# Attention outputs stored as 256 compact rows, block-by-block waits and SyncE weight loads in the second stage, and a constant row lead through two head quads

**Profiler page.** How to read it: one execution, slowest core, us unless ns; L and a number is a source line. 1 busy time by engine, 2 the same in 40 slices (tenths; PEclk the granted TensorE clock), 3 DMA queues, 4 the chain that set the end, 5 groups by cost and what they waited for, 6 DMA issues and landing times. The chain is left out here.

```text
span 2979.8 us, 40005 instructions
## 1 busy us (share of the span) xinstructions
PE 2835.2 (95%) x15584; PEld 1505.2 (51%) x15584; DVE 1954.5 (66%) x3608; ACT 1302.7 (44%) x2545; POOL 95.5 (3%) x122
## 2 busy tenths in 40 slices
PE   8949999999999989999999999799999998999998
PEld 4423333333333323333333333577778777888887
DVE  7979999887777679999877774533333334334333
ACT  0005666677777746666777776211111111110110
POOL 0030200011000020000000000000000000000000
PEclk9969999999999989999999999899999999999999
DMA  5541350017000080000001000422222123111100
GB/s 152 164 97 35 53 76 5 5 17 88 5 8 5 13 111 9 5 5 5 1 5 38 27 9 23 132 69 71 72 72 72 51 95 132 44 42 63 64 15 22
DMA packets 101529, 147.32 MB, mean 49 GB/s; under 512 B 30608, under 2 KB 68112, under 8 KB 97648
## 3 DMA queue, kind: packets, MB, share of 16 engines
q1 hardware_dynamic: 81824, 107.13, 11.5%
q0 software_dynamic: 5472, 23.34, 6.2%
q10 hardware_dynamic: 14064, 14.56, 1.7%
HBM read 93.74 MB, written 51.25 MB: 49 GB/s over the span
## 5 line engine op out<-in xcount | busy, mean ns | idle before, releaser
L528 DVE TENSOR_REDUCE at_segmax<-at_row 128x1 f32<-128x512 f32 (+3 forms) x2304 | 1329.2, 638 | 257.3 <-PE at_row L451 191.5
L592 ACT ACTIVATE at_probs<-at_key 128x512 f32<-128x512 f32 (+3 forms) x2304 | 1136.8, 567 | 552.6 <-PE at_key L467 374.2
L451 PE MATMUL at_row<-fr_k_stack,fr_q_stack 96*128 96x512 bf16 (+3 forms) x1152 | 397.9, 376 | 33.4 <-POOL at_values L364 28.5
L467 PE MATMUL at_key<-fr_q_stack,fr_k_stack 99*128 99x512 bf16 (+3 forms) x1152 | 416.9, 365 | 11.3 <-DMA fr_q_stack<-maxima 10.6
L451 PE MATMUL at_row<-at_k_stack,at_q_stack 96*128 96x512 bf16 (+3 forms) x1152 | 413.7, 364 | 0.6 <-DVE at_segmax L528 0.4
L467 PE MATMUL at_key<-at_q_stack,at_k_stack 99*128 99x512 bf16 (+3 forms) x1152 | 395.3, 364 | 8.1 <-ACT at_probs L592 7.2
L486 PE MATMUL at_o<-at_probs,fr_values 128*32 128x512 f32 (+3 forms) x2304 | 288.3, 573 | 0.0
L486 PE MATMUL at_o<-at_probs,at_values 128*32 128x512 f32 (+3 forms) x2304 | 287.0, 571 | 0.0
L451 PEld LDWEIGHTS at_row<-fr_k_stack,fr_q_stack 96*128 96x128 bf16 x1152 | 111.0, 99 | 305.2 <-DVE at_segmax L528 198.5
L451 PEld LDWEIGHTS at_row<-at_k_stack,at_q_stack 96*128 96x128 bf16 x1152 | 111.9, 97 | 290.6 <-DVE at_segmax L528 209.9
L891 PE MATMUL wi_f<-wi_h_h,wi_h1w_h 128*128 128x512 f32 x512 | 206.1, 402 | 22.1 <-DVE wi_h_l L960 22.1
(11 more groups left out here) (126 smaller groups left out, 2776.7 us busy)
## 6 DMA issues: line engine op xcount, KB each, us to landing
hidden<-wi_h SPq DMA_DIRECT2D x64, 256.0 KB, 2.0
outputs<-at_outs SPq DMA_DIRECT2D x32, 256.0 KB, 2.0
fr_o<-outputs SPq DMA_DIRECT2D x8, 1024.0 KB, 7.8
fr_recip<-denominators SPq DMA_DIRECT2D x32, 256.0 KB, 5.2
na_h2f<-hidden SPq DMA_DIRECT2D x8, 1024.0 KB, 7.8
q_parts<-pr_parts SPq DMA_DIRECT2D x48, 128.0 KB, 1.9
k_parts<-pr_parts SPq DMA_DIRECT2D x48, 128.0 KB, 2.2
at_q_stack<-q_parts POOLq DMA_DIRECT2D x48, 128.0 KB, 23.4
```

The lines of the kernel that those rows point to most:

```text
L451: last = nc.tensor.matmul(bank[:, 0:w], qst[u][0:SROWS, c, h, i * P:(i + 1) * P], kst[u][0:SROWS, h, s * CH:s * CH + w], start=True, stop= ...
L467: last = nc.tensor.matmul(bank[:, q0:CH], kst[u][0:SROWS + PARTS, h, j * P:(j + 1) * P], qst[u][0:SROWS + PARTS, c, h, q0:CH], start=True, ...
L528: nc.vector.tensor_reduce(segmax[:, n % 2, h * TPC + i, s:s + 1], row_ps[r % RING_R][:, 0:w], op=ALU.max, axis=AX.X).then_inc(rows_taken, 1)
L592: nc.scalar.activation(probs[:, g % RING_P, h, q0:CH], key_ps[m % RING_K][:, q0:CH], ACT.Exp).then_inc(probs_ready, 1)
```

**Starting point.**

- measured time, median of 3: 2985.21 us
- profiled execution: time / span: 2981.59 us / 2979.8 us
- mean granted TensorE clock: 0.976
- TensorE matmul busy: 2835.2 us (95%)
- VectorE busy: 1954.5 us (66%)
- ScalarE busy: 1302.7 us (44%)
- GpSimd busy: 95.5 us (3%)
- mean DMA throughput: 49 GB/s

**Reference program.**

```
# x: (1, 4096, 256) f32, 16 heads of 16, D_HID = 1024
q, k = rope(heads(x @ Wq.T + bq)), rope(heads(x @ Wk.T + bk)); v = heads(x @ Wv.T + bv)
att = softmax(where(tril, q @ k.T / 4, -inf)); y = merge_heads(att @ v)
x1 = layernorm(x + y @ Wo.T + bo)
h = silu(tlin(x1, w1, s1)) * tlin(x1, w2, s2)      # 256 -> 1024, tlin(x, w, s) = (x @ w.T) * s
h = gelu(tlin(h, h1, hs1)); h = gelu(tlin(h, h2, hs2))   # 1024 -> 1024, exact gelu
out = layernorm(x1 + tlin(h, w3, s3))              # 1024 -> 256
```

**Modification.** Six things are done. (1) Each block's output is stored as four pieces of 17 rows into a compact array with 16 output rows and one denominator row for each head; the projection reads two full blocks of 128 rows instead of four, the weights Wo come in one load with rows permuted to match, and the zero fill is gone. Reciprocals of the denominators are spread by eight small loads for each chunk instead of four broadcasts, and VectorE scales two blocks instead of four. (2) In the first of each chunk's eight h1 products, TensorE waits for each of the eight moving blocks when it comes to it, not for all at its start. (3) The eight loads of h1 are issued by SyncE at the start of `widen`, not by ScalarE; the load of the next chunk's outputs stands behind the second of them. (4) VectorE inverts the next chunk's denominators ahead of the fifth gated pair instead of ahead of the first. (5) In quads 1 and 2 the row lead is held at the size of the largest block; in quads 0 and 3 the formula gives what it gave. (6) Counts of waits follow.

```diff
@@ -272,7 +272,10 @@
             if (j, h) == (0, 0):
                 start = key_cols
             rise = size[n + 1] if n + 1 < NQUAD * NCH else 0
-            goal = min(total, start + size[n] + SLACK + (key_cols - start) * rise // size[n])
+            lead = size[n] + (key_cols - start) * (rise - size[n]) // size[n]
+            if blocks[n][0] not in (0, NQUAD - 1):
+                lead = max(size)
+            goal = min(total, key_cols + lead + SLACK)
             while r < len(rows) and (row_cols < goal or rows[r][1] == TURN):
                 m, i, _, s = rows[r]
                 row_cols += 0 if i == TURN else row_width(blocks[m][1], i, s)
...
@@ -400,7 +403,8 @@
             def store_out(n):
                 quad, c = blocks[n]
                 sp.wait_ge(out_taken, n + 1)
-                sp.dma_start(o_d[c, quad, :, :], outs[:, n % 2, :]).then_inc(out_stored[n % 2], 16)
+                for h in range(QUAD):
+                    sp.dma_start(o_d[c, :, quad * QUAD + h, :], outs[32 * h:32 * h + VW, n % 2, :]).then_inc(out_stored[n % 2], 16)
 
             load_first(0)
             sp.dma_start(ident32[:, :], io["ident"]).then_inc(consts_loaded, 16)
...
@@ -421,16 +425,15 @@
                     n = out_after[g]
                     store_out(n)
                     if n == prep_block:
-                        sp.wait_ge(prep.filled, 1)
                         prep.load_consts(sp)
                     if n == prep_block + 1:
-                        sp.wait_ge(out_stored[prep_block % 2], 16 * (prep_block // 2 + 1))
+                        sp.wait_ge(out_stored[prep_block % 2], 16 * QUAD * (prep_block // 2 + 1))
                         prep.load(sp, 0)
                 if g == rows_done:
                     prep.spread(sp, 0)
             prep.store_x1(sp, 0)
             for i in range(2):
-                sp.wait_ge(out_stored[i], 16 * (NB // 2))
+                sp.wait_ge(out_stored[i], 16 * QUAD * (NB // 2))
 
         @block.tensor
         def _(pe):
...
@@ -620,11 +623,11 @@
         self.w2 = [place(f"w2_{a}", (2 + k) * W, [P, DH, F], F32R) for k, a in enumerate("hl")]
         self.w_raw = [place("w1_raw", W, [P, DH, F]), place("w2_raw", 3 * W, [P, DH, F])]
         at = 4 * W
-        self.o = place("o", at, [P, 2, NQUAD, CH])
-        self.x = place("x", at + 2 * NQUAD * CH, [P, 2, TPC, D])
-        self.recip = place("recip", at + 2 * NQUAD * CH + 2 * TPC * D, [P, NQUAD, CH])
+        self.o = place("o", at, [P, 2, DH, CH])
+        self.x = place("x", at + 2 * DH * CH, [P, 2, TPC, D])
+        self.recip = place("recip", at + 2 * DH * CH + 2 * TPC * D, [P, CH])
         self.x1 = place("x1", 2 * STACK, [P, TPC, D])
-        self.wo = place("wo", 2 * STACK + TPC * D, [P, NQUAD, D])
+        self.wo = place("wo", 2 * STACK + TPC * D, [P, DH, D])
 
         self.h2w_high = place("h2w_h", 0, [P, FK, F], F32R)
         self.h2w_raw = place("h2w_raw", FK * F, [P, FK, F])
...
@@ -692,10 +695,8 @@
 
     def fill(self, pool):
         front = self.front
-        self.nc.gpsimd.memset(front.wo[:, :, :], 0.0).then_inc(self.filled, 1)
+        self.nc.gpsimd.memset(front.power[:, :], -0.5).then_inc(self.filled, 1)
         pool.wait_ge(self.filled, 1)
-        self.nc.gpsimd.memset(front.power[:, :], -0.5).then_inc(self.filled, 1)
-        pool.wait_ge(self.filled, 2)
 
     def load_consts(self, queue):
         front, io = self.front, self.io
...
@@ -704,32 +705,31 @@
         queue.dma_start(front.bo[:, :], io["bo"].partition_broadcast(P)).then_inc(self.consts_loaded, 16)
         for dst, src in ((front.s1, "s1"), (front.s2, "s2"), (front.hs, "hs1")):
             queue.dma_start(dst[:, :], io[src]).then_inc(self.consts_loaded, 16)
-        for h in range(QUAD):
-            queue.dma_start(front.wo[32 * h:32 * h + HD, :, :],
-                            io["WoT"].rearrange("(q h d) o -> h d q o", q=NQUAD, d=HD)[h]).then_inc(self.consts_loaded, 16)
-
-    CONSTS = 16 * (4 + QUAD)
+        queue.dma_start(front.wo[:, :, :], io["WoT"].rearrange("(a p) o -> p a o", p=P)).then_inc(self.consts_loaded, 16)
+
+    CONSTS = 16 * 5
+    COPIES = P // HEADS
 
     def load(self, queue, n):
 
         u, c = n % 2, NCH - 1 - n
-        queue.dma_start(self.den[:, u, :], self.o_d[c].rearrange("q (h e) t -> q h e t", e=32)[:, :, HD, :]
-                        .rearrange("q h (a b) -> q h a b", b=HEADS * CH // P)).then_inc(self.den_loaded[u], 16)
-        queue.dma_start(self.front.o[:, u, :, :], self.o_d[c].rearrange("q p t -> p q t")).then_inc(self.o_loaded[u], 16)
+        queue.dma_start(self.den[:, u, :], self.o_d[c, HD].rearrange("h (a b) -> (h a) b", b=HEADS * CH // P)
+                        ).then_inc(self.den_loaded[u], 16)
+        queue.dma_start(self.front.o[:, u, :, :], self.o_d[c, 0:HD].rearrange("(a e) h t -> (e h) a t", a=DH)
+                        ).then_inc(self.o_loaded[u], 16)
         queue.dma_start(self.front.x[:, u, :, :], self.io["x"].rearrange("(n i p) d -> n p i d", i=TPC, p=P)[c]
                         ).then_inc(self.x_loaded[u], 16)
 
     def spread(self, queue, n):
 
         queue.wait_ge(self.den_ready, n + 1)
-        queue.dma_start(self.den_d[n].rearrange("q h (a b) -> (q h a) b", b=HEADS * CH // P), self.den[:, n % 2, :]
+        queue.dma_start(self.den_d[n].rearrange("h (a b) -> (h a) b", b=HEADS * CH // P), self.den[:, n % 2, :]
                         ).then_inc(self.den_stored, 16)
         queue.wait_ge(self.den_stored, 16 * (n + 1))
         if n > 0:
-            queue.wait_ge(self.y_ready, NQUAD * n)
-        for h in range(QUAD):
-            queue.dma_start(self.front.recip[32 * h:32 * h + 32, :, :], self.den_d[n, :, h, :].partition_broadcast(32)
-                            ).then_inc(self.recip_loaded, 16)
+            queue.wait_ge(self.y_ready, DH * n)
+        for e in range(self.COPIES):
+            queue.dma_start(self.front.recip[HEADS * e:HEADS * (e + 1), :], self.den_d[n]).then_inc(self.recip_loaded, 16)
 
     def store_x1(self, queue, n):
         queue.wait_ge(self.x1_ready, TPC * (n + 1))
...
@@ -743,10 +743,10 @@
     def project(self, pe, n, i, bank):
 
         tile = slice(i * P, (i + 1) * P)
-        pe.wait_ge(self.y_ready, NQUAD * (n + 1))
-        for q in range(NQUAD):
-            last = self.nc.tensor.matmul(bank[:, (i % 2) * D:(i % 2 + 1) * D], self.front.o[:, n % 2, q, tile],
-                                         self.front.wo[:, q, :], start=(q == 0), stop=(q == NQUAD - 1))
+        pe.wait_ge(self.y_ready, DH * (n + 1))
+        for a in range(DH):
+            last = self.nc.tensor.matmul(bank[:, (i % 2) * D:(i % 2 + 1) * D], self.front.o[:, n % 2, a, tile],
+                                         self.front.wo[:, a, :], start=(a == 0), stop=(a == DH - 1))
         if i % 2:
             last.then_inc(self.proj_ready, 1)
...
@@ -765,10 +765,10 @@
     def scale(self, dve, n):
 
         dve.wait_ge(self.o_loaded[n % 2], 16 * (n // 2 + 1))
-        dve.wait_ge(self.recip_loaded, 16 * QUAD * (n + 1))
+        dve.wait_ge(self.recip_loaded, 16 * self.COPIES * (n + 1))
         o = self.front.o
-        for q in range(NQUAD):
-            self.nc.vector.tensor_tensor(o[:, n % 2, q, :], o[:, n % 2, q, :], self.front.recip[:, q, :], ALU.mult
+        for a in range(DH):
+            self.nc.vector.tensor_tensor(o[:, n % 2, a, :], o[:, n % 2, a, :], self.front.recip[:, :], ALU.mult
                                          ).then_inc(self.y_ready, 1)
 
     NORM = 4
...
@@ -857,7 +857,11 @@
 
         @block.sync
         def _(sp):
-            prep.load(sp, 1)
+            for k in range(FK):
+                sp.dma_start(h1w_raw[:, :, k * P:(k + 1) * P],
+                             io["h1T"].rearrange("(c p) f -> p c f", p=P)[:, :, k * P:(k + 1) * P]).then_inc(h1w_loaded[k], 16)
+                if k == 1:
+                    prep.load(sp, 1)
             for n in range(NCH):
                 if n + 1 < NCH:
                     prep.spread(sp, n + 1)
...
@@ -883,10 +887,12 @@
 
         @block.tensor
         def _(pe):
-            def product(bank, w, moving, count, cols):
+            def product(bank, w, moving, count, cols, made=None, before=0):
 
                 m = 0
                 for c in range(count):
+                    if made is not None:
+                        pe.wait_ge(made, before + c + 1)
                     for a, b in ((0, 0), (0, 1), (1, 0)):
                         last = nc.tensor.matmul(bank[:, :], w[a][:, c, cols], moving(b, c),
                                                 start=(m == 0), stop=(m == 3 * count - 1))
...
@@ -911,21 +917,17 @@
                             prep.project(pe, n + 1, i, pb[i // 2])
                     if n + 1 < NCH and k == 7:
                         prep.turn(pe, n + 1, pb)
-                    if k == 0:
-                        pe.wait_ge(h1_ready, FK * (n + 1))
                     if n == 0:
                         pe.wait_ge(h1w_split, 2 * (k + 1))
```

(20 more changed lines are left out.)

**Forecast.** The prediction took TensorE, its matmuls busy for 95% of the span, to bound the kernel. Gains of 28 + 21 + 10 + 12 + 8 = 79 us gave 2906 us, 8 in 10 between 2890 and 2928.

**After the run.** New time over old: 0.969, so faster.

The changed kernel takes 2891.68 us (median of 4 runs, 2888.47 to 2893.94), the kernel before 2985.66 us in the same comparison (2982.28 to 2986.55). The ratio is 0.969, with a 95% interval of 0.9675 to 0.9705, so the gain is 94.0 us. The time forecast was 2906 us, from 2890 to 2928.

A forecast was written before the change was run, and what follows sets the result against it.

The forecast's parts named there:

- Projection: Wo projection matmuls: half of each chunk's 32 records of 0.221 us go, 3.5 us a chunk, 28 us over eight chunks.
- First h1 product: TensorE's 22.1 us of waits for the last low part over eight chunks: about 21 us go.
- Clock: Low granted clock around the gaps over 50, 100 and 30 us cost about 7 + 3 + 7 us; 8 counted as regained.
- Start of the second stage: TensorE's 12.3 us wait for the gated result, from late silu and denominators: both causes moved, about 10 us go.
- Row lead: Turn from quad 1 to quad 2: maxima stored long before, TensorE's 10.6 us wait and small ones nearby go, 12 us.
- The smaller stores are off the path and bring nothing: Smaller output stores, and VectorE's saved scaling, claimed to be off the path and to bring nothing.
- The way to the slower side: SyncE's added issues deliver maxima, denominators and h1 weights late; TensorE waits more than 79 us, about 2995 us; slower 0.015.

**Why the time fell by 94 us, and where the prediction was right and wrong.**

The main cause is that TensorE, which bounds the kernel, lost three kinds of gap and 128 matmul records, and that gaps that closed also gave back time at the lower clock. Undoing each part of the changed kernel alone priced it: the block-by-block wait ahead of the first h1 product 32.3 us (2924.0 against 2891.7 us), the projection's matmuls 26.1 us (2917.8 us with each group issued twice), the SyncE issues 13.4 us (2905.1 us with ScalarE issuing again). The row lead is worth 21.8 us where output stores have 32 rows (2904.7 against 2882.9 us). Against these 93.6 us stands what the 17-row stores cost, 6 to 9 us even with the new lead. Some 8 us are assigned by no run: with 32-row stores the kernel takes 2882.9 us, which with the 93.6 us makes 2976.5 us, against 2984.1 us measured for the kernel before on that chip. Each of these prices is known to a few us only.

The forecast of 2906 us (2890 to 2928) held the measured 2891.7 us by 1.7 us, and part of that is luck. Time that the forecast left out and that was gained, 10 us of it behind the short gaps, was in part offset by a cost that it put at nothing, that of the 17-row stores; with 32-row stores the time, 2882.9 us, lies outside the range.

- **Projection: 28 us forecast, right.** Half of the 256 records at 0.221 us each were to vanish. They did, and putting 128 back cost 26.1 us.
- **First h1 product: 21 us forecast, undersized; this is the step that failed most.** It took the eight waits of 2.8 us at their length and nothing more. The mechanism held: with the eight moving blocks awaited one by one, all 22.1 us of waiting vanished. But the trace of before shows matmuls 0.43 us apart instead of 0.23 us for 3.4 us, at a granted clock of 0.50, at or behind six of the eight waits, which cost 1.7 us each. With all blocks awaited at once again, the time rose by 32.3 us, which is 22.1 us of waits and 6 x 1.7 = 10.2 us of clock.
- **Clock: 8 us forecast, near for the stretches that it counted, and incomplete.** It priced three stretches, at the turn of the quads and at the start of the second stage, at about 17 us, and counted 8 without giving a reason. In much of their low-clock time TensorE was waiting and lost nothing: halving its busy time at the lower level gives 11.3 us lost there before and 4.7 us now, so 6.6 us came back. That 8 was near is luck. The 10.2 us behind the short gaps it left out; in coarse windows they hardly show (0.98 over 410 us). Over the whole span the same estimate gives 17 us (39.8 to 22.6 us).
- **Start of the second stage: 10 us forecast plus its share of the clock, right in size and half right in cause.** With ScalarE issuing the h1 loads again, 13.4 us came back, of them 10.8 us as one wait. The second cause named, the denominators that VectorE waited 9.4 us for, was none: they were ready at 1885.8 us, 15 us before the silu.
- **Row lead: 12 us of waits plus its share of the clock forecast, right for the stores of before.** A lead of the largest block lets the maxima arrive before the load of the next quad fills the DMA engines: in the changed kernel they land in 1.8 us. With 32-row stores the former lead cost 21.8 us: a wait of 11.0 us, the lower clock behind it (about 8 us by the same estimate), and a few us that no row explains.
- **"The smaller stores are off the path and bring nothing": wrong.** They have fewer bytes (34 KB each, four a block, for 256 KB), but move at 25 GB/s one after the other. The last four landed 3.3 to 6.8 us after their issue, where the old store of a whole block took 2.0 us at the median. TensorE leaves the attention stage only when the last has landed, so its wait there grew from 3.2 to 9.0 us; stores of 32 rows brought it to 4.2 us and the time down to 2882.9 us. With the former lead they would have done more harm: the maxima queued behind them landed after 41.4 us instead of 12.7 us, TensorE waited 25.9 us, and the kernel took 2926.8 us, against 2904.7 us with 32-row stores. So the 17-row stores cost 22 us with the former lead and 6 to 9 us with the longer one, which hides the rest.
- **The way to the slower side** named SyncE as the bottleneck, delivering maxima late. With 17-row stores and the former lead the maxima were late, but the cause was the shape of the stores and not SyncE's issuing: 32-row stores take longer to issue (0.42 us against 0.28 us at the median) and were faster.

The windows of 1 us behind one short gap show 0.50 and 1.00, with one of 0.90 in which the clock changed, so values between, such as 0.85 over 50 us, are mixtures of the two. The Trainium skill (TensorE: Matmul & The Clock Gate, Part 1: The HAM clock gate (the "warmup" mystery)) says that the engine's clock has only two states, half and full; the trace agrees.

**What to carry to other kernels.**

Price a gap of the bounding TensorE by its length plus the slow matmuls behind it, read from the timeline right after it and not from a coarse window: here 22.1 us of short waits were worth 32.3 us. The mean of the granted clock over a span is no price either, as it counts the time in which TensorE waits: 0.024 x 2979.8 = 71.5 us by the mean, about 40 us by its busy time at the lower clock. When a store is reshaped, look at how long it takes to land and what stands behind it in its queue; fewer bytes in a row count like 17 were slower than more bytes in 32 rows. And when one part of a change hides what another part costs, as the longer lead did here, undoing the first alone overstates its worth.

**What the runs showed of the hardware that was not expected.**

- Stores of 17 rows of 2 KB moved at a flat 25 GB/s, one after the other (the changed kernel, 1851 to 1861 us); four stores of 32 rows moved their 262 KB in about 2 us, some 130 GB/s (an estimate from the kernel with 32-row stores, 1853 to 1855 us). Each 17-row store gave its semaphore 2 updates, each 32-row store 16.
- A small transfer of 12 KB behind eight such stores took 41.4 us to land while another queue kept the DMA engines busy, against 13.3 us behind eight stores of 32 rows.
- A gap of 2.75 us was enough for the granted clock to fall to 0.50 for 3.4 us in six of eight cases, in the kernel before and again when the wait was put back.
